# Block transposes on VectorE, masked head sums and a dense self product in a two-layer perceiver kernel

## The chip, the cores and the metric

The kernel runs on one core of a Trainium2 chip. The metric is the device time of one execution in microseconds (us); the number given is the median of three. Every tensor is 32-bit floating point.

## The reference

The input x holds 64 sequences of 32 tokens with 128 features; ctx holds 64 sequences of 257 tokens with 128 features. Two layers are computed, each of three residual blocks, each of which reads a layer norm without weights:

```
x = x + xattn(layernorm(x), ctx)   # 16 heads of 8: 32 queries, 257 keys; layer 0 with a mask that
                                   # doubles kept scores and sets the others to -1e9
x = x + attn(layernorm(x))         # 16 heads of 8: causal, 32 x 32; layer 0 adds a Pluecker term to
                                   # the logits, layer 1 sets masked logits to -1e10
x = x + ffn(layernorm(x))          # router picks 2 of 8 experts; layer 0: silu(gate) * up, 256 wide,
                                   # layer 1: relu, 512 wide, with biases
```

## The kernel before, in words

**Jobs.** Four sequences (GB = 4) make a job: 128 token rows, one per partition. There are 16 groups and two layers, so 32 jobs (`JOBS`, job n = 16 * layer + group). Three streams (`STREAMS`) hold buffers of their own, job n uses stream n % 3, and so up to three jobs are under way.

**Cross attention.** For a job, TensorE projects keys (`kproj`) and values (`vproj`, `kvtail` for the 257th key), ACT and VectorE empty the banks. The layer norm (`ln`, L1430 to L1432 on VectorE, L976 and L978 on GpSimd; then `lnT`, L1437 on VectorE, L1114 on TensorE, L1294 on ScalarE) gives queries (`qproj`), which GpSimd spreads with zeros (`bq`, L1000) so that one product serves four heads. Scores are 16 products of 128 rows (four heads by 32 queries) by 257 keys per job (`scores`, L1128); `soft` finds the maximum (VectorE, L1449 or L1453) and the exponentials with their sums (ScalarE, L1303 or L1306). `ptrans` turns the weights 128 x 128 at a time on TensorE (L1135), ScalarE copies them (L1314), and `pv` (L1148) multiplies with the values. The product has a row per value feature and a column per (sequence, head in its quartet, query), and only a quarter of it is wanted.

Three steps finish it. `tailV`: GpSimd copies the weight of the 257th key 32 times (L1044), TensorE transposes it (L1158), ScalarE multiplies it by that key's value (L1321), VectorE adds the product of `pv` (L1471). `sel` and `rT`: the reciprocals of the sums (L1458), spread on GpSimd with a mask (L1007) and transposed on TensorE (L1165). `norm`: VectorE multiplies the two (L1485) and GpSimd adds the four head places in two steps (L1031, L1034). `oproj` (L1171, L1490) projects and adds the residual.

**Self attention.** `qk`, `kself`, `vself` project, with the values as 32 x 32 blocks (L1184, copied by L1347). `lines` to `jlines` form the Pluecker term in layer 0 (VectorE L1495 to L1505, a power on GpSimd L1014). `sscore` makes the logits (L1210), masks them (L1516, in layer 1 also L1521), takes the maximum (L1525), subtracts it on GpSimd (L1025), exponentials on ScalarE (L1357). `snorm` sums and inverts (L1462, L1464) and scales the weights on GpSimd (L1038). `sptrans` transposes them on TensorE (L1216) and copies them on ScalarE (L1360). `spv` multiplies with the values in 16 products of 32 x 32 tiles (L1227). `norm` and `oproj` follow as before, with a fixed mask in place of the reciprocals.

**Experts.** After `route`, the groups of a layer are worked in parts (`PARTS`). A sparse part sorts its tokens by expert, scatters them to memory (`scat`, L1052), reads tiles of 128 rows, runs each through one expert (`tT`, `tup` L1260, `tdown` L1268) and gathers the results (`gath`, L1062; `mix`, L1657). It has 2 tiles per group and 7 more. A dense part is one group run through all 8 experts from its own rows (8 tiles, no scatter or gather). Before, layer 1 has parts of 8, 5, 1, 1 and 1 groups.

**Order.** Each engine runs a fixed list. `build_order` makes the lists with a greedy planner over the costs of `step_parts`, the starting times in `FIRST`, eight PSUM banks, and priorities (`BONUS`, `WHEN`, `WHEN_PART`, `LAG_TILE`). The queues are in order: an instruction that waits holds all behind it on its engine. SyncE issues nearly all transfers; at its start it clears the rows in memory for the scatter with two transfers of 1.47 MB.

## Time and profile before

| | |
|---|---|
| three runs | 951.41, 956.71, 950.03 us; median 951.41 |
| profiled execution | span 952.7 us, 28854 instructions; no time beside the span is listed for it |
| busy share | TensorE 90%, ScalarE 74%, VectorE 72%, GpSimd 59% |
| chain that ended last | TensorE 48%, VectorE 14%, GpSimd 13%, ScalarE 11%, issue 7%, transfers 5% |
| moved | 112.46 MB, mean 118 GB/s |

The first and the last instruction of the profiled execution bound its span. The span lies between the fastest and the slowest of the three runs. A busy share is a mean over stages. The groups of instructions give the union of their time as busy time and the mean length of one; matmuls overlap, so the time for which one occupies TensorE is read from the pace of a run of them, not from its length.

### The profile page before, as it was taken

The page shows a single profiled execution, that of the slowest core. Times are in us where ns is not written, and L with a number is a line of the kernel's source. Part 1 is how long each engine was busy: PE and PEld are TensorE (multiplying, and loading weights), DVE is VectorE, ACT ScalarE, POOL GpSimd, SP SyncE. Part 2 cuts the span into 40 slices and gives each one's busy share as a digit, 9 for nine tenths or more (in the row PEclk, how much of TensorE's full clock was granted, in tenths as well). Part 3 has the DMA queues.
Part 4 walks back from the last instruction along what each step waited for, and adds up shares of the span by engine and source line. Part 5 has one row for each costly group of instructions (what it writes and reads, how often), then busy time and mean ns, then how long its engine had stood idle before and what let it go on. Part 6 is the DMA issues. An engine that isn't in the chain of part 4 may idle for free.

```text
span 952.7 us, 28854 instructions
## 1 busy us (share of the span) xinstructions
PE 858.1 (90%) x9934; PEld 694.0 (73%) x9934; DVE 689.3 (72%) x2333; ACT 708.2 (74%) x2309; POOL 566.5 (59%) x755
## 2 busy tenths in 40 slices
PE   6986999999888898998988899988889999999997
PEld 4665676667666777776766788766666888888887
DVE  3856777777777757877785677888785866755785
ACT  4975889899888657687889577888889785676422
POOL 5567666666688534587668623676578444653540
PEclk9999899999999999999999999999999999999999
DMA  8744111111142463231022176120041355788786
GB/s 242 232 118 124 40 46 46 47 48 50 48 141 68 115 183 110 79 90 38 24 69 98 43 230 177 49 74 27 24 167 36 108 153 160 239 239 250 217 285 188
DMA packets 73230, 112.46 MB, mean 118 GB/s; under 512 B 9024, under 2 KB 52672, under 8 KB 72960
## 3 DMA queue, kind: packets, MB, share of 16 engines
q1 hardware_dynamic: 69376, 103.01, 36.6%
q0 software_dynamic: 3712, 7.61, 2.8%
q8 instruction: 83, 1.36, 0.6%
q14 instruction: 59, 0.48, 0.2%
HBM read 95.36 MB, written 15.22 MB: 116 GB/s over the span
## 4 chain that ended last, share of the span: by engine, by line
PE 48%; DVE 14%; POOL 13%; ACT 11%; issue 7%; DMA 5%; SPq 1%; POOLq 0%; DVEq 0%; ACTq 0%
PE bank L1260 8%; PE bank L1268 7%; PE bank L1135 5%; PE bank L1128 4%; PE bank L1148 4%; PE bank L1210 4%; ACT P L1303 3%; POOL rows L1052 3%; PE bank L1102 3%; PE bank L1095 2%; PE bank L1227 2%; ACT P L1306 2%; ACT PT L1314 2%; POOL lrn L1014 2%; POOL rstd L978 1%
## 5 line engine op out<-in xcount | busy, mean ns | idle before, releaser
L1314 ACT COPY PT<-bank 128x512 f32<-128x512 f32 x256 | 155.8, 615 | 15.3 <-PE bank L1135 14.0
L1135 PE MATMUL bank<-cst,P 128*128 128x128 f32 x1024 | 154.2, 280 | 9.6 <-ACT P L1306 3.5
L1303 ACT ACTIVATE P<-P,nmax 128x257 f32<-128x257 f32 x256 | 133.1, 523 | 25.3 <-DVE nmax L1449 25.3
L1306 ACT ACTIVATE P<-bank,nmax 128x257 f32<-128x257 f32 x256 | 128.4, 511 | 28.0 <-DVE nmax L1453 27.6
L1135 PEld LDWEIGHTS bank<-cst,P 128*128 128x128 f32 x1024 | 115.9, 143 | 42.7 <-issue 21.4
L1449 DVE CUSTOM_DVE_ANT_0 P<-bank,maskb 128x257 f32<-128x257 f32 x256 | 111.4, 476 | 7.8 <-PE bank L1128 7.3
L1128 PE MATMUL bank<-KT,spread 32*128 32x257 f32 x1024 | 92.7, 432 | 22.9 <-ACT P L1306 5.2
L1453 DVE TENSOR_REDUCE nmax<-bank 128x1 f32<-128x257 f32 x256 | 96.0, 413 | 14.0 <-PE bank L1128 13.8
L1268 PE MATMUL bank<-blob,hT 128*128 128x128 f32 x696 | 96.9, 281 | 5.1 <-DVE hT L1627 3.0
L1260 PE MATMUL bank<-xgT,blob 128*128 128x128 f32 x688 | 90.6, 278 | 5.0 <-issue 4.0
L1268 PEld LDWEIGHTS bank<-blob,hT 128*128 128x128 f32 x696 | 85.4, 192 | 12.4 <-issue 9.2
L1000 POOL TENSOR_TENSOR spread<-qs,cst 128x512 f32<-128x512 f32 x64 | 67.0, 1047 | 39.3 <-ACT qs L1327 27.2
L1260 PEld LDWEIGHTS bank<-xgT,blob 128*128 128x128 f32 x688 | 82.6, 192 | 8.7 <-issue 7.3
L1031 POOL TENSOR_TENSOR On<-On 128x256 f32<-128x256 f32 x64 | 46.8, 732 | 67.3 <-DVE On L1485 66.8
L1095 PE MATMUL bank<-ctxT,wsq 128*128 128x512 f32 x128 | 67.7, 626 | 12.2 <-DMA ctxT<-ctx_in 7.4
L1062 POOL DMA_INDIRECT yb<-made,row x58 | 57.4, 990 | 32.9 <-issue 13.0
L1128 PEld LDWEIGHTS bank<-KT,spread 32*128 32x128 f32 x1024 | 42.3, 185 | 46.0 <-issue 31.4
L1052 POOL DMA_INDIRECT rows<-xnall,row x58 | 59.0, 1018 | 19.1 <-issue 16.1
L1148 PE MATMUL bank<-PT,V 128*32 128x128 f32 x2048 | 69.9, 278 | 0.4 <-ACT PT L1314 0.3
L1102 PE MATMUL bank<-wsq,ctxT 128*128 128x128 f32 x512 | 66.8, 279 | 0.3 <-ACT xgT L1369 0.2
L1380 ACT ACTIVATE hT<-bank,blob 128x128 f32<-128x128 f32 x128 | 36.9, 382 | 37.4 <-PE bank L1260 37.0
L1102 PEld LDWEIGHTS bank<-wsq,ctxT 128*128 128x128 f32 x512 | 61.0, 192 | 2.8 <-issue 1.8
(155 smaller groups left out, 2108.3 us busy)
## 6 DMA issues: line engine op xcount, KB each, us to landing
blob<-blob_in SPq DMA_DIRECT2D x64, 578.0 KB, 4.8
blob<-blob_in SPq DMA_DIRECT2D x46, 384.0 KB, 3.7
ctxT<-ctx_in SPq DMA_DIRECT2D x32, 514.0 KB, 3.7
maskb<-bias SPq DMA_DIRECT2D x52, 129.0 KB, 2.8
xg<-rows SPq DMA_DIRECT2D x86, 64.0 KB
made<-yt SPq DMA_DIRECT2D x86, 64.0 KB, 3.3
rows<-xg SPq DMA_DIRECT2D x2, 1472.0 KB, 13.7
bias<-hT SPq DMA_DIRECT2D x13, 129.0 KB, 2.6
```

The costliest lines, as they stand in the source:

```text
L1052: pool.indirect_dma_start(out=rows_d[p % 2], out_offset=bass.IndirectOffsetOnAxis(ap=row[p][:, k:k + 1], axis=0), in_=xnall[:, g, :], in_o ...
L1102: ins = nc.tensor.matmul(ps[:, k * 128:k * 128 + 128], ctxT[s][:, a:a + 128], w(f"v{l}"), start=True, stop=True)
L1128: nc.tensor.matmul(bank[bank_of[step, g]][:, 0:SK], BQ[s][rows, m, :, :], KT[s][rows, m, :], start=True, stop=True, tile_position=(32 * g, ...
L1135: ins = nc.tensor.transpose(ps[:, k * 128:k * 128 + 128], P[s][:, 2 * m + k // 2, (k % 2) * 128:(k % 2) * 128 + 128], ident)
L1148: ins = nc.tensor.matmul(ps[32 * g:32 * g + 32, 128 * b:128 * b + 128], V[s][:, 2 * b + k, 32 * g:32 * g + 32], PT[:, place_of[n, b][0], ( ...
L1260: ins = nc.tensor.matmul(ps[:, k * 128:k * 128 + 128], blob[q % NW][:, k * 128:k * 128 + 128], tokens, start=True, stop=True)
L1268: ins = nc.tensor.matmul(ps[:, 0:128], hT[:, q % NH, k * 128:k * 128 + 128], blob[q % NW][:, 512 + 128 * k:640 + 128 * k], start=(k == 0), ...
L1303: nc.scalar.activation(P[s][:, m, :], P[s][:, m, :], ACT.Exp, bias=nmax[s][:, m:m + 1], scale=-1.0, accum_out=sums[s][:, m:m + 1]).then_in ...
L1306: nc.scalar.activation(P[s][:, m, :], ps[:, 0:SK], ACT.Exp, bias=nmax[s][:, m:m + 1], accum_out=sums[s][:, m:m + 1]).then_inc(exp_done[s], 1)
L1314: nc.scalar.copy(PT[:, where, m % 2 * 512:m % 2 * 512 + 512], ps[:, :]).then_inc(pt_done[s], 1)
L1449: nc.vector.tensor_tensor_reduce(P[s][:, m, :], ps[:, 0:SK], mbias[s][:, b, :], mscale[s][:, b:b + 1], LOWEST, ALU.add, ALU.min, nmax[s][: ...
L1453: nc.vector.tensor_reduce(nmax[s][:, m:m + 1], ps[:, 0:SK], X, ALU.max, negate=True).then_inc(max_done[s], 1)
```

## The change

- `tailV`, `rT` and the TensorE part of `sptrans` go. `sel` makes, on VectorE, the reciprocals and two transposes in blocks of 32 x 32 (`weight`: the 257th weight, `inverse`: the reciprocals), each repeated 8 times; GpSimd multiplies `weight` by the value (`tailp`).
- The value columns are permuted on the host (`vo`), so that a head's place is found by the column mask `head_j`. `pv` reads the weights in another order. `norm` is now five VectorE instructions: the four places added with masks, straight from PSUM, then the product with `inverse`.
- `sptrans` is a block transpose on VectorE of unscaled weights; `snorm` sums, inverts and transposes the reciprocals, and `norm` applies them. `spv` is four products of 128 x 128 with a block-diagonal value tile `VB`, which ScalarE fills in four copies.
- The normalisation in `lnT` moves from VectorE to GpSimd, and so do the four products of `lines`. The mask of layer 1 becomes one minimum.
- The parts of layer 1 are 9, 5, 1 and 1 groups. Rows are cleared in four transfers placed by the planner. The planner's costs and priorities are new.

In the order of the cuts below: the parts, the planner's costs, `lnT` on GpSimd (its VectorE instruction goes), `rT` on TensorE (`tailV` and `sptrans` had four such transposes each), `spv`, `vself`, `sel`, `sptrans`, the places 1 to 3 of `norm` (place 0 is alike and adds `tailp`), and the mask of layer 1.

```diff
-PARTS = ((0, 0, 8, False), (0, 8, 16, False), (1, 0, 8, False), (1, 8, 13, False), (1, 13, 14, True), (1, 14, 15, True), (1, 15, 16, True))
+PARTS = ((0, 0, 8, False), (0, 8, 16, False), (1, 0, 9, False), (1, 9, 14, False), (1, 14, 15, True), (1, 15, 16, True))
...
-        "tailV": ((POOL, .58), (PE, 4 * TR + .02), (VACT, 1.04), (DVE, .61)),
-        "sel": ((DVE, .17), (POOL, 1.02)), "rT": ((PE, 4 * TR + .02),), "norm": ((DVE, .6), (POOL, 1.32)),
+        "sel": ((DVE, .62), (POOL, .45)), "norm": ((DVE, 1.3),),
...
-        "snorm": ((DVE, .89), (POOL, 1.05)), "sptrans": ((PE, 4 * TR + .03), (VACT, .47)), "spv": ((PE, .92),),
+        "snorm": ((DVE, 1.15),), "sptrans": ((DVE, .62),), "spv": ((PE, 4 * MM),), "zero": ((SP, 2.4),),
...
+                elif kind == "lnT":
+                    nc.gpsimd.tensor_scalar(xnall[:, g, :] if m == 2 else xn[s][:, :], xall[:, g, :], mv[s][:, 0:1], rstd[s][:, 0:1],
+                                            ALU.subtract, ALU.mult).then_inc(xn_done[s], 1)
...
-                    for b in range(GB):
-                        ins = nc.tensor.transpose(
-                            ps[:, 128 * b:128 * b + 128],
-                            wsel[s][:, NGR * b:NGR * b + NGR, :, :], ident)
...
                     for b in range(GB):
-                        for g in range(NGR):
-                            rows = slice(32 * g, 32 * g + 32)
-                            ins = nc.tensor.matmul(ps[rows, 128 * b:128 * b + 128], VS[s][rows, b, :],
-                                                   sS[s][rows, 4 * b:4 * b + 4, :], start=True, stop=True,
-                                                   tile_position=(32 * g, 32 * g))
+                        ins = nc.tensor.matmul(ps[:, 128 * b:128 * b + 128], VB[s][:, b, :], sS[s][:, 4 * b:4 * b + 4, :],
+                                               start=True, stop=True)
...
-                    nc.scalar.copy(VS[s], ps[:, 0:128].rearrange("p (b f) -> p b f", b=GB)).then_inc(vs_done[s], 1)
+                    for j in range(J):
+                        rows = slice(32 * j, 32 * j + 32)
+                        ins = nc.scalar.copy(VB[s][rows, :, rows], ps[rows, 0:128].rearrange("p (b f) -> p b f", b=GB))
...
+                    nc.vector.transpose(weight[s], P[s][:, :, KM].unsqueeze(2).broadcast_to((128, U, DH))).then_inc(sel_step[s], 1)
+                    nc.vector.transpose(inverse[s], rsum[s][:, :].unsqueeze(2).broadcast_to((128, U, DH))).then_inc(sel_step[s], 1)
...
+                    nc.vector.transpose(sS[s][:, :, :], sP[s][:, :, :]).then_inc(selfT_done[s], 1)
...
+                    for g in range(1, NGR):
+                        nc.vector.scalar_tensor_tensor(On[s], products[:, :, g, :], own[:, g:g + 1], On[s], ALU.mult,
+                                                       ALU.add).then_inc(on_done[s], 1)
+                    nc.vector.tensor_tensor(On[s], On[s], inverse[s], ALU.mult).then_inc(on_done[s], 1)
...
-                    if l:
-                        nc.vector.tensor_tensor(sS[s][:, :, :], sS[s][:, :, :],
-                                                c("causal1").unsqueeze(1).broadcast_to((128, U, S)),
-                                                ALU.add).then_inc(soft[s], 1)
```

## Rows read from the trace of the kernel before

**Rows 1.** The page: busy time by engine, its share of the span, instructions.
```profile
PE 858.1 (90%) x9934; PEld 694.0 (73%) x9934; DVE 689.3 (72%) x2333; ACT 708.2 (74%) x2309; POOL 566.5 (59%) x755
```

**Rows 2.** Windows: length, then busy us (count) by engine, clock, DMA share, GB/s.
```profile
0.00:100.00 100.00, 78.20 (x792) 57.29 (x792) 59.99 (x218) 69.40 (x209) 63.55 (x82) 0.95 0.61 173
100.00:230.00 130.00, 118.63 (x1459) 89.86 (x1456) 99.97 (x382) 117.25 (x378) 84.26 (x112) 1.00 0.17 48
...
800.00:850.00 50.00, 48.08 (x462) 43.31 (x462) 34.66 (x123) 32.38 (x118) 29.94 (x38) 1.00 0.75 225
...
925.00:953.00 28.00, 22.14 (x184) 20.98 (x184) 14.98 (x51) 6.86 (x24) 0.00 (x0) 1.00 0.65 210
90.00:95.00 5.00, 2.05 (x17) 1.22 (x17) 4.69 (x14) 1.21 (x5) 3.61 (x5) 0.90 0.48 139
95.00:100.00 5.00, 5.00 (x49) 3.36 (x49) 3.65 (x17) 3.81 (x13) 3.49 (x6) 0.50 0.15 54
```

**Rows 3.** Groups of instructions, TensorE: busy, mean ns; idle before, releaser.
```profile
L1227 PE MATMUL bank<-P 32*32 32x128 f32 x1024 | 37.1, 285 | 1.4 <-issue 1.4
L1216 PE MATMUL bank<-cst,P 128*128 128x128 f32 x128 | 21.2, 291 | 3.8 <-POOL P L1038 2.9 <-DVE nmax L1449 0.8
L1158 PE MATMUL bank<-cst,tails 128*128 128x128 f32 x128 | 19.5, 275 | 1.3 <-POOL tails L1044 0.9 <-ACT P L1335 0.4
```

**Rows 4.** The chain that ended last, pieces from 878 us: start, us, what.
```profile
878.79 0.44 PE bank L1158 x4
...
893.24 0.89 PE bank L1260 x8
...
905.82 1.01 PE bank L1227 x32
```

**Rows 5.** Groups of instructions, ScalarE.
```profile
L1321 ACT ACTIVATE On<-bank,vt 128x128 f32<-128x128 f32 x128 | 37.2, 391 | 13.0 <-PE bank L1158 12.7
L1360 ACT COPY P<-bank 128x512 f32<-128x512 f32 x32 | 18.9, 592 | 8.4 <-PE bank L1216 8.2
L1347 ACT COPY P<-bank 128x128 f32<-128x128 f32 x32 | 9.3, 291 | 2.3 <-PE bank L1184 2.2
```

**Rows 6.** Groups of instructions, VectorE.
```profile
L1437 DVE TENSOR_SCALAR xn<-xall,mv,rstd 128x128 f32<-128x128 f32 x64 | 26.2, 411 | 8.7 <-POOL rstd L978 6.9 <-ACT xnT L1294 0.9 <-issue 0.3
L1657 DVE SCALAR_TENSOR_TENSOR xall<-yb,share,xall 128x128 f32<-128x128 f32 x58 | 24.3, 419 | 8.3 <-DMA yb<-made,row 4.9
L1471 DVE TENSOR_TENSOR On<-bank,On 128x512 f32<-128x512 f32 x32 | 22.0, 689 | 15.9 <-PE bank L1148 11.9 <-ACT On L1321 3.8
L1485 DVE TENSOR_TENSOR On<-bank,cst 128x512 f32<-128x512 f32 x32 | 22.0, 688 | 13.2 <-PE bank L1227 12.8
...
L1490 DVE TENSOR_TENSOR xall<-bank,xpb 128x128 f32<-128x128 f32 x64 | 18.3, 286 | 14.2 <-PE bank L1171 13.8
...
L1498 DVE TENSOR_TENSOR P<-P 128x96 f32<-128x96 f32 x16 | 11.7, 733 | 0.6
```

**Rows 7.** Groups of instructions, GpSimd.
```profile
L1031 POOL TENSOR_TENSOR On<-On 128x256 f32<-128x256 f32 x64 | 46.8, 732 | 67.3 <-DVE On L1485 66.8
...
L1038 POOL TENSOR_TENSOR P<-P,rsum 128x512 f32<-128x512 f32 x32 | 33.6, 1050 | 27.2 <-DVE rsum L1464 27.2
...
L992 POOL TENSOR_TENSOR xpb<-xall,bo 128x128 f32<-128x128 f32 x64 | 29.3, 460 | 16.8 <-DVE xall L1490 16.5
```

**Rows 8.** The timeline from 102 us: start, us, engine, line, operation.
```profile
102.55 0.26 DVE L1498 TENSOR_TENSOR P<-P 128x96 f32<-128x96 f32 x1
...
103.16 1.04 POOL L1000 TENSOR_TENSOR spread<-qs,cst 128x512 f32<-128x512 f32 x1 [0.92 <-ACT qs L1327]
...
103.42 0.81 DVE L1505 TENSOR_SCALAR lss<-lss 128x16 f32<-128x16 f32 x1
```

**Rows 9.** The page, DMA issues: count, KB each, median us to landing.
```profile
blob<-blob_in SPq DMA_DIRECT2D x64, 578.0 KB, 4.8
...
rows<-xg SPq DMA_DIRECT2D x2, 1472.0 KB, 13.7
```

More of the change, by code:

```diff
@@ L45 @@
 NJ = 2 * NG
+NZ = 4
 JOBS = [(l, g) for l in range(2) for g in range(NG)]
@@ L101 @@
 MM, TR = 0.227, 0.1125
-TILED = {"scores": 1, "pv": 2, "vself": 2, "spv": 3}
+TILED = {"scores": 1, "pv": 2, "vself": 2}
 SWITCH = 0.1
@@ L191, in attention @@
             add("bo", 0, 0)
+            for k in range(NZ):
+                add("zero", 0, k)
         if again:
@@ L235, in attention @@
                     add("lines", n, 0, ("lnT", n, 1, VACT))
-                    add("linesN", n, 0, ("lines", n, 0, DVE))
+                    add("linesN", n, 0, ("lines", n, 0, POOL))
                     add("linesU", n, 0, ("linesN", n, 0, POOL))
@@ L241, in attention @@
                     *([] if l else [("linesT", n, 0, POOL), ("jlines", n, 0, VACT)]))
+                add("sptrans", n, 0, ("sscore", n, 0, VACT))
                 add("snorm", n, 0, ("sscore", n, 0, VACT))
-                add("sptrans", n, 0, ("snorm", n, 0, POOL))
-                add("spv", n, 0, ("sptrans", n, 0, VACT), ("vself", n, 0, VACT))
-            add("norm", n, m, *([("spv", n, 0, PE)] if m else [("rT", n, 0, PE), ("tailV", n, 0, DVE)]))
-            add("oproj", n, m, ("norm", n, m, POOL), dve=[("xpb", n, m, POOL)])
+                add("spv", n, 0, ("sptrans", n, 0, DVE), ("vself", n, 0, VACT))
+            add("norm", n, m, *([("spv", n, 0, PE), ("snorm", n, 0, DVE)] if m else [("pv", n, PAIRS - 1, PE), ("sel", n, 0, POOL)]))
+            add("oproj", n, m, ("norm", n, m, DVE), dve=[("xpb", n, m, POOL)])
             add("ln", n, m + 1, ("oproj", n, m, DVE))
@@ L429, in problem @@
         elif kind == "norm" and e == DVE:
-            frees[k] = number["spv" if m else "rT", n, 0, PE]
+            frees[k] = number["spv" if m else "pv", n, 0, PE]
         elif kind == "kself":
             frees[k] = number["qk", n, 0, PE]
-        elif kind == "tailV" and e == DVE:
-            frees[k] = number["pv", n, 0, PE]
         elif (kind in FREED and e == FREED[kind] and (kind, e) != ("lnT", DVE)) or (
@@ L900, in _ @@
                     load_ctx(n)
+                elif kind == "zero":
+                    a, b = [TMAX * (m // 2 + k) // (NZ // 2) for k in range(2)]
+                    sp.dma_start(rows_d[m % 2][128 * a:128 * b, :].rearrange("(t p) d -> p t d", p=128),
+                                 xg[:, 0, :].unsqueeze(1).broadcast_to((128, b - a, 128))).then_inc(rows_clear, 16)
                 elif kind == "maskin":
@@ L1212, in _ @@
                     ins.then_inc(full, 1)
-                elif kind == "sptrans":
-                    pe.wait_ge(self_pool[s], at(i, 2, 2))
-                    for b in range(GB):
-                        ins = nc.tensor.transpose(ps[:, 128 * b:128 * b + 128], sP[s][:, 4 * b:4 * b + 4, :],
-                                                  ident)
-                    ins.then_inc(full, 1)
                 elif kind == "spv":
@@ L1354, in _ @@
                 elif kind == "sscore":
-                    act.wait_ge(self_pool[s], at(i, 2, 1))
+                    act.wait_ge(self_pool[s], at(i, 1, 1))
                     nc.scalar.activation(sP[s][:, :, :], sS[s][:, :, :], ACT.Exp).then_inc(self_act[s], 1)
-                elif kind == "sptrans":
-                    wait_full(act, step)
-                    nc.scalar.copy(sS[s][:, :, :], ps[:, :]).then_inc(self_act[s], 1)
                 elif kind == "route":
```

345 lines of the change are left out of this document (149 added, 196 removed).

## The prediction, made before the changed kernel was run

> **What bounds the kernel now.** I began with the page's busy times [rows 1]: TensorE is busy for 858.1 of 952.7 us, 90%, the others for 59 to 74%. A share is a mean, so I went on to the windows by stage [rows 2]. From 100 to 230 us only attention runs, and two engines are near full: TensorE 118.6 of 130 us (91%), ScalarE 117.3 (90%), VectorE 100.0 (77%). From 800 to 850 us most work is expert tiles, and TensorE stands alone at 96%. The first 100 us, with transfers at 61% of their engines' time, leave TensorE idle for 22 us, and the last 28 us for 6 us. So TensorE is the first bound, in attention with ScalarE close behind. A busy TensorE also hides slack, since instructions overlap; what one costs is read from the pace in the chain of waits [rows 4]: four transposes in 0.44 us, 0.11 us each; eight passes of 128 columns in 0.89 us, 0.111 each (a product takes two); 32 tiled passes of the self product in 1.01 us.
>
> The sum is made against the profiled span of 952.7 us. Nothing is listed around it, and the median of the runs, 951.4 us, is 1.3 us below; I take 1.3 off at the end.
>
> **TensorE's terms.** Twelve transposes per job go: four each of `tailV`, `rT` and `sptrans`. 12 x 0.11 x 32 = 42.2 us by pace [rows 4]; by busy time one such group holds 19.5 to 21.2 us [rows 3], three of them some 61 us, which includes the drain behind each burst. The self product goes from 1.01 us to four products, 8 x 0.111 = 0.89 us: 0.12 x 32 = 3.8 us [rows 3, 4]. `pv` has the same passes in another order; I cost it at nothing, between nothing and, if reading groups of 32 columns were as slow as a fresh start, some 0.2 us a job.
>
> The parts of layer 1 had 23 + 17 + 8 + 8 + 8 = 64 tiles and get 25 + 17 + 8 + 8 = 58. A tile has 16 passes, 16 x 0.111 = 1.78 us: 6 x 1.78 = 10.7 us, less 0.2 us for two more transposes of rows. The six weight loads of 578 KB that go [rows 9] are 3.5 MB in a stage that moves 210 to 225 GB/s [rows 2], 15 us of its transfers, so the tiles are not held by them instead. Two more scatters and two more gathers lie on GpSimd, which does nothing in the last 28 us and is at 60% from 800 us on [rows 2]: no cost. TensorE's sum is 42.2 + 3.8 + 10.5 = 56.5 us.
>
> **ScalarE.** `tailV` (37.2 us busy) and the copy of `sptrans` (18.9) go. `vself` becomes four copies instead of one. One took 0.291 us [rows 5]; three more by that are 0.87 us a job, 28 us. The new ones are of 32 partitions; between nothing and 28 us, and I take 28, since the fixed part rules such short copies. So ScalarE is relieved of at least 28 us, 0.9 us a job, to 680 us, against TensorE's 1.4 us a job in attention.
>
> **VectorE.** Out: `tailV` 22.0 and two products of `norm`, 22.0 each; the normalisation, 96 x 0.411 = 39.5; the second mask of layer 1, 16 x 0.69 = 11.0; four products of `lines`, 64 at between 0.26 (one that found its way free) and 0.733 us (the mean of L1498), 17 to 47, I take 30 [rows 6, 8]. Together 146. In: `norm`, 64 times four masked passes and a product. A pass of 128 columns out of PSUM with a second tensor took 0.286 us, one with a per-partition scalar 0.419 [rows 6]; I take 0.35 in between, 64 x (4 x 0.35 + 0.29) = 108 us. The planner has 1.3 us for what I make 1.7. The block transposes are in no row. A pass of the same shape is the nearest: 0.286 us for 128 columns, 0.689 for 512 [rows 6], which gives 96 x 0.286 + 32 x 0.689 = 49.5 us. Below, nothing at all; above, if each queued as L1498 did and the long ones took a GpSimd pass of that shape, 1.05 us [rows 6, 7], 104 us. I take 50, the rows of the same shape. In all +158 - 146 = +12, less some 6 for the tiles: VectorE goes from 689 to about 695 us, 77% of 897. It stays under TensorE, but its cover shrinks.
>
> The page "VectorE: DVE Perf Modes" of the Trainium skill, section "The three transpose paths", gives 311 ns for a block transpose of 128 x 128 in 16 bits; 96 of these are 30 us, an estimate by it, 2.5 us above my share for the short ones. The same page, "Rules for kernel authors", tells one to minimise the count of chained operations, which speaks against a sum in five steps in place of two.
>
> **GpSimd.** Out: the copy for `tailV` and the spread of `sel` (each at most a pass of 512, 33.6), the two sums of `norm` (46.8 and about 29 at 0.46), the scaling of `snorm` (33.6) [rows 7]. In: 96 normalisations, 64 products of `lines` and 32 of `sel`, 192 x 0.46 = 88 us. The normalisation has two scalars; 0.46 to 0.73 us bounds it [rows 7]. GpSimd ends near 478 to 505 us, with slack everywhere. Queued behind a normalisation that waits for its variance are the spreads that the next scores need (`bq`); it waits 0.05 to 0.3 us longer than on VectorE (0.411 against 0.46 to 0.73), three times per job, beside two other jobs: nothing on the sum.
>
> The Trainium skill, "GPSIMD Engine Reference", section "Performance versus the Vector engine", has elementwise work on GpSimd at about twice VectorE's time; the rows have 0.460 against 0.286 us, 1.6 times. By that rule the move loses, as it would if GpSimd were the bound; its share of 59% says it is not.
>
> **Waits.** GpSimd stood idle 66.8 us for VectorE's product in `norm`, and L1038 27.2 us for the reciprocals [rows 7]: these round trips go. TensorE waited for L1038 2.9 us and for the copy of the 257th weights 0.9 [rows 3]. The self chain loses a GpSimd pass (1.05), a transpose and a copy (0.59) and gains 0.69 on VectorE [rows 5 to 7]. What is late next is VectorE's queue. The new priorities I can't cost from rows.
>
> **Start.** The two clears of 1.47 MB took 13.7 us each to land [rows 9] in the first 100 us; spread out, they free the loads of the first jobs. Between 0 and 3 us, I take 1.
>
> **Sum.** 952.7 - 56.5 - 1 = 895.2, less 1.3 to the median: 894. In attention ScalarE, at 90%, gives back less than TensorE: where both bind, 0.9 us a job in place of 1.4, a loss of 0.5 x 32 = 16 us if everywhere; attention without tiles is about a third of the run, so I add 5. Forecast: 899 us.
>
> **Rivals.**
> - *Idle time shrinks too.* TensorE's idle 94.6 us [rows 1] has waits that the shorter chains remove. With a quarter of it gone, 899 - 24 = 875 us. For it: the 94 us of GpSimd waits above. Against: of TensorE's own waits only some 4 us name a removed step [rows 3].
> - *ScalarE binds in attention.* The gain is 28 us there, plus 10.5 for the tiles and 1: 952.7 - 39.5 - 1.3 = 912 us. For it: 90% against 91% [rows 2].
> - *VectorE becomes a second bound.* It has 5 more new short instructions on each `norm` and waits in its queue. With transposes at their upper bound (+54 us) and masked passes at 0.419 (+18), it is at 767 us, 85% of 899, near what ScalarE shows in attention. Half of that excess is then seen: 899 + 36 = 935 us.
> - *VectorE queues behind GpSimd: slower.* L1505, a pass over 16 columns, held VectorE from 103.42 to 104.23 us and ended with GpSimd's L1000, at 104.20 [rows 8]. If each of the 14 new VectorE instructions per job (10 of `norm`, 4 transposes) paid 0.47 us (0.733 less 0.26, rows 6, 8), that is 6.6 us a job, 211 us; VectorE would be at 906 us, and at 95% use the kernel at 954 and more; I say 960 us. It decides from where VectorE passes TensorE's 802 us, 3.3 us a job. Against it: L1471 and L1485, with one operand in PSUM, show means of 0.689 and 0.688 [rows 6], with no such queueing in them, and eight of the 14 are of that kind. The "GPSIMD Engine Reference", section "Specifications", has the interface shared where a VectorE instruction has two inputs in SBUF or runs in a 2-port mode; by that rule the eight go free, as the rows have it.
> - *No effect.* The order stalls by itself and takes the gain: 950 us.
>
> One more cost lies inside the range. The clock was 0.50 from 95 to 100 us, after 5 us in which TensorE was busy for 2.05 [rows 2]: the lower of its two levels, 1.2 GHz. A less loaded TensorE may meet this more often; each such stretch costs about 2.5 us.
>
> **Chances.** Forecast 0.45, idle shrinks 0.20, ScalarE 0.17, VectorE a second bound 0.08, no effect 0.05, slower 0.05. The range reaches from 872 (the second case, a little past it) to 925, between the third and fourth: it leaves out the last two, most of VectorE's and the ends of the second, 0.2 in all. A measurement of this kernel tells about 1% (9.5 us) from no change. Faster by more than that: 0.90; within: 0.05; slower: 0.05.
>
> **What would show it.** TensorE's instructions fall by 384 + 768 + 96 - 2 = 1246; its busy time is near 800 us at 89%. L1158, L1165 and L1216 have no successors. ScalarE is near 680 us, its four value copies near 0.29 each; if they are far less, that term was too dear. VectorE's masked passes stand at 0.35 and its short transposes near 0.29; if the window of the first attention jobs has VectorE above 88%, the fourth case is true. GpSimd is near 490 us. The forecast is wrong if TensorE's share falls below 86% with no engine above it, for then waits, not work, set the time.

## The result and the profile after

The changed kernel takes 948.27 us (median of 20 runs, 940.12 to 953.33) against 951.05 us for the kernel before on the same chips (20 runs, 947.58 to 957.23). The ratio is 0.9962, with a 95% interval of 0.9944 to 0.9979. The forecast was 899 us, in a range of 872 to 925. Of some 52 us, 3 came.

The first part of the page of the kernel after gives the span and, by engine, busy us, share and instructions.

```profile
span 950.2 us, 26375 instructions
PE 840.6 (88%) x8688; PEld 666.2 (70%) x8688; DVE 684.9 (72%) x2485; ACT 682.4 (72%) x2235; POOL 521.1 (55%) x730
PEclk9997899799979999989888999999899999999999
```

Against [rows 1] TensorE has 1246 instructions fewer, exactly as forecast, and ScalarE is 26 us lighter. But TensorE's busy time fell by 17.5 us, not by some 58, and its idle time rose from 94.6 to 109.6 us. No other engine is above it. Two windows of the kernel after (length, busy us (count) of TensorE, its weight loads, VectorE, ScalarE and GpSimd, granted clock, transfers' share, GB/s) say where.

```profile
100.00:230.00 130.00, 117.57 (x1278) 88.41 (x1277) 96.32 (x386) 112.16 (x361) 75.22 (x113) 0.95 0.17 47
...
400.00:600.00 200.00, 176.73 (x1813) 139.69 (x1802) 146.07 (x492) 141.91 (x462) 105.66 (x149) 0.92 0.30 90
```

From 100 to 230 us TensorE issued 181 instructions fewer than in [rows 2] and was busy for nearly the same time (117.6 us against 118.6). Its clock was 0.95 there, 1.00 before; from 400 to 600 us it was 0.92. Over the run the clock averages 0.953, against 0.987 for the profiled run before. The shortfall of the clock is (1 - 0.953) x 950.2 = 44.6 us against (1 - 0.987) x 952.7 = 12.4, 32 us more. Only where TensorE was busy is that time lost to work; taken in windows of 5 us, the shortfall times the busy share adds up to 39 against 10 us, 28 more. With 15 us of new idle time and the 2.5 us by which the profiled span is shorter, that is 46 of the 56.5 us that the forecast took out of TensorE's work. So most of the freed time shows up again as gaps, and as work at a lower clock behind them. This says where the time went, not why.

One such place, in five windows of 5 us of the kernel after (same columns):

```profile
160.00:165.00 5.00, 3.04 (x48) 2.10 (x47) 2.77 (x8) 4.17 (x14) 4.11 (x8) 1.00 0.02 3
165.00:170.00 5.00, 4.00 (x23) 2.15 (x23) 4.21 (x18) 2.26 (x9) 3.42 (x3) 0.54 0.00 0
170.00:175.00 5.00, 4.76 (x26) 3.71 (x30) 3.33 (x19) 4.26 (x15) 3.87 (x6) 0.50 0.01 2
175.00:180.00 5.00, 5.00 (x32) 4.35 (x29) 3.01 (x14) 3.05 (x13) 0.00 (x0) 0.59 0.00 0
180.00:185.00 5.00, 5.00 (x57) 2.86 (x55) 4.03 (x13) 5.00 (x19) 2.05 (x2) 1.00 0.42 107
```

TensorE was busy for 3.04 of 5 us, then ran near 0.5 (1.2 GHz) for about 15 us, getting through 23 to 32 instructions in 5 us instead of 57, and looks fully busy at the end of it.

The chain of work that ended last has TensorE at 36%, where the kernel before had 48%:

```profile
PE 36%; DVE 19%; POOL 13%; ACT 13%; issue 10%; DMA 7%; SPq 1%; POOLq 0%; DVEq 0%; ACTq 0%
```

The groups of instructions of the kernel after that answer to the priced ones (busy, mean ns | idle before, releaser):

```profile
L1442 DVE SCALAR_TENSOR_TENSOR heads<-bank,cst,heads 128x128 f32<-128x128 f32 x192 | 67.3, 351 | 6.8
L1449 DVE TENSOR_TENSOR heads<-heads 128x128 f32<-128x128 f32 x64 | 21.3, 334 | 7.0 <-DVE heads L1442 0.5
L1415 DVE STREAM_TRANSPOSE P<-P 128x512 f32<-128x512 f32 x32 | 22.0, 688 | 0.8 <-ACT P L1312 0.7
L1409 DVE STREAM_TRANSPOSE heads<-P 128x128 f32<-128x128 f32 x32 | 8.1, 252 | 0.0
L1423 DVE STREAM_TRANSPOSE heads<-rsum 128x128 f32<-128x128 f32 x32 | 10.0, 312 | 1.1
L1301 ACT COPY VB<-bank 32x128 f32<-32x128 f32 x128 | 32.5, 254 | 2.5 <-PE bank L1153 1.3
L970 POOL TENSOR_SCALAR xn<-xall,mv,rstd 128x128 f32<-128x128 f32 x64 | 51.1, 800 | 3.6
```

The masked passes and the transposes are where they were put. The normalisation on GpSimd is not: 0.80 us, outside the bounds of 0.46 to 0.73. The waits of the kernel after (us in total, times, longest) show whom it keeps.

```profile
PE bank L1098 <- POOL xn L970: 14.1, 20, 1.9
PE bank L1140 <- DVE heads L1449: 9.8, 20, 1.4
```

These are TensorE's waits for the normalised rows and for the last product of `norm`, ahead of `oproj`. Of the steps that the change removed, [rows 3] had waits of 2.9 and 0.9 us.

### The profile page after: what moved, and what is told of

Same layout as the page of the kernel before. It is cut to its first block, busy times and chain, and to the rows that moved or that the text cites. A ratio compares the mean times of both kernels' runs of the same rounds, so it can differ in the third digit from the quotient of the medians.

```text
span 950.2 us, 26375 instructions
## 1 busy us (share of the span) xinstructions
PE 840.6 (88%) x8688; PEld 666.2 (70%) x8688; DVE 684.9 (72%) x2485; ACT 682.4 (72%) x2235; POOL 521.1 (55%) x730
## 4 chain that ended last, share of the span: by engine, by line
PE 36%; DVE 19%; POOL 13%; ACT 13%; issue 10%; DMA 7%; SPq 1%; POOLq 0%; DVEq 0%; ACTq 0%
PE bank L1220 5%; PE bank L1119 5%; DVE heads L1442 4%; PE bank L1228 4%; PE bank L1112 3%; PE bank L1179 3%; PE bank L1132 3%; POOL rows L1036 3%; DMA yb<-made,row 3%; ACT P L1263 3%; ACT PT L1274 3%; PE bank L1079 2%; ACT P L1266 2%; POOL rstd L963 2%; POOL xn L970 2%
## 5 line engine op out<-in xcount | busy, mean ns | idle before, releaser
L1274 ACT COPY PT<-bank 128x512 f32<-128x512 f32 x256 | 151.0, 595 | 35.9 <-PE bank L1119 35.1
L1119 PE MATMUL bank<-cst,P 128*128 128x128 f32 x1024 | 161.8, 291 | 9.2 <-ACT P L1266 2.8
L1119 PEld LDWEIGHTS bank<-cst,P 128*128 128x128 f32 x1024 | 122.3, 149 | 40.3 <-issue 18.9
L1266 ACT ACTIVATE P<-bank,nmax 128x257 f32<-128x257 f32 x256 | 123.7, 492 | 32.5 <-DVE nmax L1401 32.2
L1112 PE MATMUL bank<-KT,spread 32*128 32x257 f32 x1024 | 98.1, 454 | 20.5 <-ACT PT L1274 5.1
L1228 PE MATMUL bank<-blob,hT 128*128 128x128 f32 x648 | 88.9, 280 | 5.2 <-DVE hT L1577 4.8
L1228 PEld LDWEIGHTS bank<-blob,hT 128*128 128x128 f32 x648 | 78.8, 191 | 11.2 <-issue 7.8
L984 POOL TENSOR_TENSOR xpb<-xall,bo 128x128 f32<-128x128 f32 x64 | 29.1, 456 | 103.7 <-DVE xall L1453 100.8
L1442 DVE SCALAR_TENSOR_TENSOR heads<-bank,cst,heads 128x128 f32<-128x128 f32 x192 | 67.3, 351 | 6.8
L1132 PEld LDWEIGHTS bank<-PT,V 128*32 128x32 f32 x2048 | 54.7, 114 | 18.2 <-ACT PT L1274 8.7
```

Source lines behind the costliest of these rows:

```text
L1112: nc.tensor.matmul(bank[bank_of[step, g]][:, 0:SK], BQ[s][rows, m, :, :], KT[s][rows, m, :], start=True, stop=True, tile_position=(32 * g, ...
L1119: ins = nc.tensor.transpose(ps[:, k * 128:k * 128 + 128], P[s][:, 2 * m + k // 2, (k % 2) * 128:(k % 2) * 128 + 128], ident)
L1132: ins = nc.tensor.matmul(ps[32 * g:32 * g + 32, 128 * b:128 * b + 128], V[s][:, 2 * b + k, 32 * g:32 * g + 32], PTH[:, place_of[n, b][0], ...
L1228: ins = nc.tensor.matmul(ps[:, 0:128], hT[:, q % NH, k * 128:k * 128 + 128], blob[q % NW][:, 512 + 128 * k:640 + 128 * k], start=(k == 0), ...
L1266: nc.scalar.activation(P[s][:, m, :], ps[:, 0:SK], ACT.Exp, bias=nmax[s][:, m:m + 1], accum_out=sums[s][:, m:m + 1]).then_inc(exp_done[s], 1)
L1274: nc.scalar.copy(PT[:, where, m % 2 * 512:m % 2 * 512 + 512], ps[:, :]).then_inc(pt_done[s], 1)
```

## The experiments

Edits are against the kernel after where the label begins with a, against the kernel before where it begins with b. Each was timed beside the kernel before; "ratio" is the time over that of the kernel before, with its 95% interval in brackets. Differences from the kernel after are between medians of different rounds, in which the kernel before had medians from 949.17 to 951.95 us; where it matters, the difference of the ratios (0.9962 is the kernel after) is given too.

**Normalisation back on VectorE** (`a_ln_on_vector`): the `lnT` block moves from GpSimd's loop to VectorE's, at the place in the list that its start gives it.

```diff
-        orders[names[x][3]].append(names[x][:3])
+        orders[DVE if names[x][0] == "lnT" and names[x][3] == POOL else names[x][3]].append(names[x][:3])
...
```

> The changed kernel with its planner's order, and only the normalisation itself (96 instructions) issued by VectorE again, at the place in VectorE's list that its planned start gives. On GpSimd it took 0.80 us, on VectorE before 0.41, and TensorE waited 16 us for it in the changed kernel. Theory L (the late layer norm is the largest part of the lost gain): 15 to 30 us faster than the changed kernel, 920 to 933 us, and the granted clock rises above 0.97 since those gaps go. Theory N (VectorE's queue is the late one): 96 more instructions on VectorE cost as much as they free, 940 to 955 us. Theory O (the order as a whole, not one operation): within 8 us of 948.

Measured: 949.32 us, ratio to before 0.9995 (0.9966 to 1.0023). The busy line of its page:

```profile
PE 832.6 (88%) x8688; PEld 662.2 (70%) x8688; DVE 707.9 (75%) x2581; ACT 681.0 (72%) x2235; POOL 444.1 (47%) x634
```

and its wait for the rows:

```profile
PE bank L1091 <- DVE xn L1384: 19.2, 19, 2.1
```

GpSimd lost 77 us of work, VectorE took 23, and the time stayed within 3 us. TensorE's wait changed its name from GpSimd to VectorE and grew from 14.1 to 19.2 us. So the 0.80 us is a price wrongly put, but not where the forecast was lost.

**What a microsecond of TensorE costs** (`a_idle12`, `b_idle12`): four overwritten transposes at each `lnT`, ahead of its wait, in the kernel after and in the kernel before. 12 x 0.11 x 32 = 42 us of work each, as much as the change took off in transposes, though at another place in the job: the removed ones stood in `tailV`, `rT` and `sptrans`.

```diff
                 elif kind == "lnT":
+                    for _ in range(4):
+                        nc.tensor.transpose(ps[:, 0:128], ident, ident)
                     pe.wait_ge(xn_done[s], at(i, 3, m + 1))
```

> The changed kernel with 12 more TensorE transposes per job, whose result is overwritten: four after the bank is free and before the wait for the normalised rows, at each of the three layer norms of a job. They put 42 us of TensorE work back. Theory W (TensorE's work sets the time one for one): 985 to 993 us. Theory C (the removed work mostly left stretches in which the clock was granted at half, and other waits set the time): the passes lie in waits and keep the clock up, granted clock 0.975 or more, 940 to 962 us. In between, 965 to 980 us, the share tells how far TensorE's work counts.

> The kernel before with the same 12 more transposes per job, 42 us of TensorE work. The forecast took a microsecond of TensorE's work as a microsecond of time. Theory W: 951 + 42 = 990 to 996 us. Theory O (latency and the order set a good part, so that work counts for a half or less): 955 to 975 us.

Measured: after with them 954.21 us, ratio 1.0024 (0.9989 to 1.0058), 6 us above the kernel after: 0.14 us per us of work. Before with them 969.99 us, ratio 1.0209 (1.0157 to 1.0261), +21 us: 0.5 per us. So even in the kernel before, TensorE's work was worth half of what the sum had put, when added. In the kernel after it is nearly free, and the clock of the profiled run rose from 0.953 to 0.971 (means over all runs: 0.962 and 0.977). The chain of the kernel before with the added transposes:

```profile
PE 59%; DVE 13%; ACT 8%; POOL 7%; DMA 6%; issue 6%; SPq 2%; POOLq 0%; DVEq 0%; ACTq 0%
```

TensorE stood on it for 48% before. A price near one half is what such a chain suggests.

**What the three further masked passes cost** (`a_one_place`): `norm` multiplies only the first place of each head group; places 1 to 3, 192 passes, are left out.

```diff
...
-                    for g in range(1, NGR):
-                        dve.wait_ge(on_done[s], k + g)
-                        nc.vector.scalar_tensor_tensor(On[s], products[:, :, g, :], own[:, g:g + 1], On[s], ALU.mult,
-                                                       ALU.add).then_inc(on_done[s], 1)
...
```

> The changed kernel with the masked sum of the head places cut to the first place; the other three are left out, 192 VectorE instructions of 0.35 us, 67 us of VectorE's time and 1.1 us less in each of 64 chains to the output projection. Everything else as it is. Theory N (the five-step sum in VectorE's queue is what took the gain): 25 us or more faster than the changed kernel, 925 us or less. Theory C/L: VectorE at 72% has room, only the latency counts, 0 to 15 us faster, 933 to 948 us.

Measured: 921.24 us, ratio 0.9690 (0.9637 to 0.9742), 27 us under the kernel after (26 by the ratios) for 67 us of passes. Per microsecond that is 0.4, against 0.14 for TensorE's added work: VectorE at 72% is dearer here than TensorE at 88%.

```profile
PE 816.8 (89%) x8688; PEld 654.4 (71%) x8688; DVE 627.0 (68%) x2293; ACT 678.8 (74%) x2235; POOL 521.4 (57%) x730
```

TensorE issued the same 8688 instructions here as in the kernel after and was busy for 23.8 us less; the clock was 0.970.

**Chain or queue** (`a_places_late`): the same three passes go behind the product of `norm`, into a tile that nobody reads. They hold VectorE's queue and the bank as long, but `oproj` no longer waits for them.

```diff
...
                     nc.vector.tensor_tensor(On[s], On[s], inverse[s], ALU.mult).then_inc(on_done[s], 1)
+                    for g in range(1, NGR):
+                        if norm_at[n, m] or g > 1:
+                            dve.wait_ge(extra, 3 * norm_at[n, m] + g - 1)
+                        nc.vector.scalar_tensor_tensor(unused[:, :, :], products[:, :, g, :], own[:, g:g + 1], unused[:, :, :], ALU.mult,
+                                                       ALU.add).then_inc(extra, 1)
```

> The changed kernel with as many VectorE instructions as it has, but the masked sums of the places 1 to 3 are issued behind the product that the output projection waits for, and their result is used by nothing (the output leaves these places out). So VectorE's work is that of the changed kernel and the chain to the projection is that of the run with one place. Theory Q (the 67 us in VectorE's in-order queue took the time): near the changed kernel, 940 to 950 us. Theory S (the longer chain took it): near the run with one place, 918 to 930 us.

Measured: 940.23 us, ratio 0.9896 (0.9865 to 0.9926). Of the 27 us, 8 (6 by the ratios) are the chain from `norm` to `oproj` and 19 are the load on the queue or the bank held longer, which this run does not tell apart: 0.28 us per us of passes.

**The same passes in the kernel before** (`b_three_before`, `b_three_behind`): 192 unused masked passes ahead of `norm`'s product, or behind it.

```diff
...
+                    for g in range(3):
+                        if norm_at[n, m] or g:
+                            dve.wait_ge(extra, 3 * norm_at[n, m] + g)
+                        nc.vector.scalar_tensor_tensor(unused[:, :], ps[:, 128 * g:128 * g + 128], c("head_j")[:, g:g + 1], unused[:, :],
+                                                       ALU.mult, ALU.add).then_inc(extra, 1)
...
```

> The kernel before with three masked passes of 128 columns out of PSUM, as the changed kernel's sum has them, ahead of the product in each of its 64 head sums; their result is used by nothing, the product waits for them. 67 us more work on VectorE and 1.1 us more in each chain. If the kernel before is as touchy as the changed one (which gained 27 us by leaving them out): 970 to 980 us. If VectorE at 72% had room for them, as the forecast took it: 951 to 960 us.

> The same three passes in the kernel before, behind the product, so that only VectorE's queue and the PSUM bank are held longer. Theory Q: the same time as with them ahead, within 5 us. Theory S: 951 to 960 us, at least 10 us less than with them ahead.

Measured: ahead 1011.67 us, ratio 1.0645 (1.0600 to 1.0689), +61 us; behind 992.56 us, ratio 1.0415 (1.0361 to 1.0469), +42 us. The passes, by the group of the first of the two kernels:

```profile
L1493 DVE SCALAR_TENSOR_TENSOR unused<-bank,cst,unused 128x128 f32<-128x128 f32 x192 | 67.1, 349 | 22.9 <-PE bank L1230 15.1 <-PE bank L1168 2.1
```

67.1 us put on an engine with a share of 72% cost 0.9 and 0.6 us each, more than twice the price in the kernel after. Both times lie above all that were expected; putting the passes behind the product saved 19 us, where one of the two theories had at least 10. That adding to a queue laid out without the work costs more than taking work away returns would fit; the two prices are from different kernels, so it isn't shown.

**The tiles alone** (`b_parts`): parts of 9, 5, 1 and 1 groups in the kernel before, with the planner's priorities searched anew, since the list of steps changes.

```diff
-PARTS = ((0, 0, 8, False), (0, 8, 16, False), (1, 0, 8, False), (1, 8, 13, False), (1, 13, 14, True), (1, 14, 15, True), (1, 15, 16, True))
+PARTS = ((0, 0, 8, False), (0, 8, 16, False), (1, 0, 9, False), (1, 9, 14, False), (1, 14, 15, True), (1, 15, 16, True))
...
```

> The kernel before with the expert parts of layer 1 as 9, 5, 1 and 1 groups and nothing else of the change; the planner's priorities are searched anew for it, since those of before give it no order. Six tiles less, 10.7 us of TensorE's work, and 3.5 MB less of weights. The forecast: 938 to 943 us. Theory W in the measured form (TensorE's work counts for a half in the kernel before): 944 to 949 us. Theory O (the order counts for more than this): anywhere from 935 to 965 us, since every priority has moved.

Measured: 951.86 us, ratio 1.0026 (1.0000 to 1.0052). Six tiles fewer returned nothing in this order. The forecast's 938 to 943 and the 944 to 949 at half price are missed; the wide range of the third case, in which the order counts for more, holds. The plan is new as a whole, so the price of the tiles can't be told from that of the order (see `b_new_order`).

**The transposes alone** (`b_fewer_transposes`): one of the four transposes of `tailV`, `rT` and `sptrans` is left; the kernel leaves out the other three of each, whose places in the bank keep what the bank held. Order and waits are the same. 9 x 0.11 x 32 = 31.7 us of TensorE's work go.

```diff
-                    for b in range(GB):
+                    for b in range(1):
                         ins = nc.tensor.transpose(ps[:, 128 * b:128 * b + 128],
...
```

> The kernel before with one of four TensorE transposes in each of tailV, rT and sptrans; the other three sequences are left out and keep what the bank held. Nine transposes a job less, 31.7 us of TensorE's work; the order, the copies and all of VectorE's and ScalarE's work stay. This is the forecast's main term alone. Forecast (one for one): 919 us. Measured form (adding 42 us cost 20): 936 us. Theory O (in a given order removed work leaves gaps, as it did in the changed kernel, where 42 us count for 6): 945 to 951 us, and the granted clock falls below 0.98.

Measured: 948.25 us, ratio 0.9967 (0.9938 to 0.9997): 3 us for 31.7, or 0.1 per us.

```profile
PE 837.5 (88%) x9646; PEld 667.2 (70%) x9646; DVE 690.6 (73%) x2333; ACT 705.3 (75%) x2309; POOL 564.7 (60%) x755
```

This is the purest form of the forecast's main term, nothing else having changed. TensorE's busy time fell by 20.6 us, the profiled span by 6.3, and the clock from a mean of 0.985 for the kernel before in the same rounds to 0.975. TensorE's part of the chain shrank from 48% to 40%, and ScalarE's grew from 11% to 15%, so the price of 0.1 is also far below TensorE's share of the chain:

```profile
PE 40%; ACT 15%; DVE 15%; POOL 14%; issue 8%; DMA 6%; SPq 2%; POOLq 0%; DVEq 0%; ACTq 0%
```

**A plan that knows the costs** (`a_replanned`): the planner gets what was measured, and its priorities are searched anew. Besides those shown, `sel`, `snorm` and `sptrans` are raised too.

```diff
-        "lnT": ((POOL, .45), ...
+        "lnT": ((POOL, .84), ...
-        ... "norm": ((DVE, 1.3),),
+        ... "norm": ((DVE, 1.9),),
-        "vself": ((PE, .32), (VACT, .55)), ...
+        "vself": ((PE, .37), (VACT, 1.03)), ...
```

> The changed kernel, instruction for instruction, with another order: the planner is told the measured costs (the five-step sum 1.9 us for 1.3, the normalisation 0.84 for 0.45, the four value copies 1.03 for 0.55, the sums of the self weights 1.3 for 1.15, the block transposes 0.8 for 0.62 and 0.7 for 0.62), and its priorities are searched anew from the changed kernel's. Theory P (the wrong costs made an order whose gaps took the gain): 915 to 935 us. Theory Q (VectorE's added work has to be paid whatever the order): 940 to 955 us.

Measured: 949.16 us, ratio 0.9991 (0.9958 to 1.0024). One search with the right costs found nothing better, so nothing shows that the wrong costs in the planner ate the gain.

**A new plan without the transposes, and its control** (`b_fewer_replanned`, `b_new_order`): the forecast had all engines fill the room that TensorE gives. In `b_fewer_transposes` the old order might have kept them from it. So the shortened kernel was planned anew with its lower costs; the control is the kernel before, unchanged but for priorities searched in the same way (`BONUS`, `WHEN` and the like, lists of numbers).

> The kernel before without nine of its TensorE transposes a job (31.7 us of TensorE's work, the bank keeping old sequences), as in the run with fewer transposes, but with the planner told of the shorter steps and its priorities searched anew. Theory O-fixed (removed work gives nothing only because the list was made for the longer steps): 920 to 935 us. Theory E (TensorE's work is not what sets the time in this kernel, in any list of this kind): 940 to 955 us, no different from the control by more than 8 us.

> Control: the kernel before, all its work and costs as they were, with priorities searched anew by the same search. It shows what another order does by itself: 945 to 958 us if orders of equal plan run alike; more than 10 us off 951 would mean that the order alone can hide the effects told apart here.

Measured: 963.27 us, ratio 1.0101 (1.0054 to 1.0149), and control 947.36 us, ratio 0.9967 (0.9945 to 0.9989). With 31.7 us less to do, the new plan is 16 us slower than the control, and outside both expectations. So this search did not turn the freed TensorE time into a shorter run. It also shows how much the order alone does: two searches of one kind ended 5 us below and 11 us above the kernel before (951.95 us in these rounds), the lighter kernel above. A single plan can't price a change of this size.

**What ScalarE costs** (`a_half_copies`): the copy of the transposed weights takes 256 of 512 columns, from the second use of a buffer on. The kernel leaves out the other half, which keeps old weights.

```diff
-                    nc.scalar.copy(PT[:, where, m % 2 * 512:m % 2 * 512 + 512], ps[:, :]).then_inc(pt_done[s], 1)
+                    wide = 256 if holder else 512
+                    nc.scalar.copy(PT[:, where, m % 2 * 512:m % 2 * 512 + wide], ps[:, 0:wide]).then_inc(pt_done[s], 1)
```

> The changed kernel with ScalarE's copy of the transposed weights cut from 512 to 256 columns (all but the first use of each buffer; the other half keeps old weights, so the sums over the keys leave half of the new ones out). About 0.21 us off each of some 246 copies, 50 us of ScalarE's work, and as much off each chain from the scores to the value product. Theory Q (VectorE's queue is what counts, ScalarE as little as TensorE): 940 to 948 us. Theory E (no engine is the bound; every engine's work counts for a third or so in these lists, TensorE's for least): 925 to 938 us. If ScalarE had been the bound in attention: below 920 us.

Measured: 940.83 us, ratio 0.9925 (0.9894 to 0.9956), 7.4 us under the kernel after for the 44.6 us by which ScalarE's busy time fell, 0.17 per us; by the ratios, 0.9925 against 0.9962, it is 3.5 us, 0.08 per us. The group of the copies, busy and mean:

```profile
L1275 ACT COPY PT<-bank 128x256 f32<-128x256 f32 x246 | 92.2, 376 | 39.5 <-PE bank L1119 37.7
```

**A version built on these prices** (`a_sum_on_tensor`, `a_sum_ln_on_vector`): if VectorE is dear and TensorE nearly free, the sum over the four places belongs on TensorE. GpSimd writes the reciprocals multiplied with the mask, VectorE makes one product of 512 columns, and `oproj` accumulates four products in PSUM (five with the tail) instead of one. The second also has the normalisation on VectorE. The first is planned anew with measured costs; the second keeps that order.

```diff
...
-                    nc.tensor.matmul(ps[:, 0:128], On[s], w(OUT[2 * l + m]), start=True,
-                                     stop=True).then_inc(full, 1)
+                    if m == 0:
+                        pe.wait_ge(tail_done[s], at(i, 2, 2))
+                        nc.tensor.matmul(ps[:, 0:128], tailp[s], w(OUT[2 * l]), start=True, stop=False)
+                    pe.wait_ge(on_done[s], at(i, 2, m + 1))
+                    for k in range(NGR):
+                        ins = nc.tensor.matmul(ps[:, 0:128], On4[s][:, k, :, :], w(OUT[2 * l + m]), start=(m == 1 and k == 0),
+                                               stop=(k == NGR - 1))
+                    ins.then_inc(full, 1)
...
+                    nc.vector.tensor_tensor(On4[s].rearrange("p g b s -> p b g s"), products, BQ[s], ALU.mult).then_inc(on_done[s], 1)
...
```

> A version drawn from the experiments: the head sum moves from VectorE to TensorE, whose work counts for least. GpSimd multiplies the reciprocals by the place mask (1.04 us, in the spare time of its engine, and 0.4 us more for the 257th key), VectorE multiplies the product by that in one pass of 512 columns (0.69 us for the five steps' 1.9), and the output projection adds the four places as an accumulation of four products, five for the cross attention. VectorE 77 us less, TensorE 50 us more, GpSimd some 70 us more; the planner is told the measured costs and its priorities are searched anew. With the measured prices (VectorE 0.3 to 0.4, TensorE 0.14, in the changed kernel): 948 - 27 + 7 = 928 us, 920 to 938. Theory P-late (GpSimd's mask comes late in the self chain and takes it back): 945 us or more.

> The version with the head sum on TensorE, and the normalisation issued by VectorE, at the place that its planned start on GpSimd gives, all other lists unchanged. VectorE is now at 68% and GpSimd at 64%, and TensorE waited 9.5 us for GpSimd's normalised rows. If GpSimd's 0.80 us are late where VectorE has room: 922 to 931 us. If only VectorE's queue counts (38 us more work at 0.3): 940 to 948 us. If it is as neutral as in the changed kernel: 931 to 940 us.

Measured: 935.31 us, ratio 0.9873 (0.9797 to 0.9949), and 935.12 us, ratio 0.9835 (0.9797 to 0.9872). Their medians are 13 us under that of the kernel after; by the ratios it is 8 and 12 us, and the interval of the first just touches that of the kernel after. Both are faster than the kernel before. The second's busy line:

```profile
PE 849.1 (91%) x9136; PEld 695.6 (75%) x9136; DVE 661.6 (71%) x2325; ACT 680.4 (73%) x2235; POOL 522.3 (56%) x730
```

TensorE has 448 instructions more than in the kernel after, and the time is shorter. VectorE's busy time fell from 684.9 to 637.3 us in the first, and to 661.6 in the second. Against each other the two share an order and can't be told apart in time, so the engine of the normalisation again makes no clear difference. Their gain on the kernel after comes with a new plan, and plans alone were 5 us below and 11 above; it fits the prices but doesn't prove them.

## Why the prediction was wrong

The step that failed is the first of the sum: "TensorE's terms ... 56.5 us", taken from the span microsecond for microsecond. The work did go, instruction for instruction. But a microsecond of it was worth 0.1 us when removed from the kernel before (31.7 us of transposes gave 3, between 0 and 6 by the interval), and 0.14 when added to the kernel after. The term was mis-sized some tenfold: at that price 42.2 us of transposes are worth some 4, and the 10.7 us of tiles gave nothing in the one order in which they were tried. That is enough for the whole miss: with 4 in place of 56.5 the prediction's own sum would stand at some 946 us, or 951 with the 5 us that it added for ScalarE. The step that led there is in the first paragraph: a share of 90%, and a stage with 96%, were read as "first bound". The chain in the profile before, with TensorE at 48%, already spoke against pricing its work one for one.

Of the signs that the prediction named, TensorE's busy time near 800 us did not come: it is 840.6. But its share stayed at 88%, above the 86% that was to mark the forecast as wrong; that sign failed, since the busy time had stretched along.

There was a sign against the failed step in the rows. Weight loads stood at 73% [rows 1], level with VectorE and ScalarE. The Trainium skill, "Perfetto Trace Analysis", section "Identifying the Most-Contended Engine", holds matmul busy time to be a bad measure of headroom because matmuls are pipelined, and judges TensorE by its weight loads' busy share among others. By that rule three engines stood within two points of each other in the kernel before, and TensorE was no clear bound. The prices above agree so far. The same section of the Trainium skill takes the engine with the highest figure for the most contended; that would be ScalarE at 74%, whose price of 0.1 to 0.2 in the kernel after is below VectorE's 0.3 to 0.4, so there the measurement decides.

**VectorE.** The durations held: 0.351 us for a masked pass where I took 0.35, 0.334 for the product where I took 0.29, 0.25 to 0.31 for the short transposes and 0.688 for the long one; its total was 684.9 against 695. The reason given for putting it at nothing, a share of 77% at most, does not hold: at 72% three of the four passes carry 27 us of the kernel's time, 19 with the queue and the bank and 8 with the chain. But these are prices of the passes alone. The change took as much off VectorE as it put on, its total fell by 4 us, and the way through `norm` did not get longer either: five steps of together 4 x 0.351 + 0.334 = 1.74 us stand where one pass of VectorE and two of GpSimd took 0.69 + 0.73 + 0.47 = 1.89. The last of these is

```profile
L1034 POOL TENSOR_TENSOR On<-On 128x128 f32<-128x128 f32 x64 | 30.0, 469 | 5.0
```

So on balance VectorE's term was near nothing, as forecast, for another reason than the one given. The third rival is out by its own sign: VectorE was busy for 96.3 of 130 us, 74%, in the window of the first attention jobs, not above 88%. The prediction also cited "VectorE: DVE Perf Modes" of the Trainium skill, section "Rules for kernel authors", for keeping the count of chained operations low; the version with one product in place of five steps is faster than the kernel after, which agrees with it, though that version also has a new plan.

**ScalarE.** 682.4 us against 680, in part by luck: the four value copies took 0.254 each, not 0.291, so `vself` was 5 us too dear, while the total fell by only 26 us where the steps that went and the new copies alone make 33. The 5 us for its binding in attention fell with the rest; at 0.08 to 0.17 us per us, its relief of 26 us is worth 2 to 4.

**GpSimd.** The normalisation took 0.80 us, above the upper bound of 0.73, and 77 us in all where 44 were put; the total is 521 against 478 to 505. It took 1.95 times the 0.411 us of VectorE. The Trainium skill, "GPSIMD Engine Reference", section "Performance versus the Vector engine", has GpSimd slower by 1.96 times for an addition of two tensors of 2048 columns, which I had set aside for a row (1.6 times); the normalisation, another operation on fewer columns, came out near that ratio. "Nothing on the sum" for the move was not contradicted: moving it back changed the time by 1 us, 3 by the ratios.

**Start.** The 1 us for the clears was not tried by itself.

**Waits.** The round trips of `norm` to GpSimd did go. Where removed steps had held TensorE for 3.8 us, it now waits 14.1 us for the normalised rows and 9.8 for the last product of `norm`.

**Clock.** I allowed 2.5 us for each further stretch at the lower level, inside the range. In these two traces 14 stretches, some 89 us in all, stand against 6, some 24 us. What this costs is less sure than the shortfall of the clock suggests. Over the 20 runs of the kernel after, clocks lie between 0.953 and 0.969, and a line through them gives 4.9 us per hundredth (r = -0.72); to 0.987 that would be 12 us from the mean of 0.962. These are correlations: the lower clock comes with gaps, and gaps are themselves lost time. Yet adding TensorE work raised the clock (`a_idle12`) and cost only 6 us for 42, so part of that work may have been paid for by the clock that it kept up.

**Rivals.** What happened is "no effect": "the order stalls by itself and takes the gain". It had a chance of 0.05; the time is right, and that the order is what took the gain isn't shown. That idle shrinks (875) is out, since idle time grew; so is that ScalarE binds in attention (912), as it was busy there for 112.2 of 130 us, less than before, and taking 44.6 us off it gave 4 to 7.

**What stays open.** What does set the time isn't settled. No price is one for one: a microsecond of work is worth 0.1 to 0.4 where it was taken away, 0.14 where it was added to TensorE in the kernel after, and 0.5 (TensorE) to 0.9 (VectorE, ahead of the product) where it was added to the kernel before. GpSimd has no price of its own. TensorE's 0.5 added and 0.1 removed are from the same kernel but from different places in the job, so the place may count as well as the direction. The prices fit three streams of jobs on five lists that are worked strictly in order, in which a step's delay is passed on and an earlier end only opens a gap. This is argued, not shown; I tried no kernel with a fourth stream or with a queue that can pass a waiting step. Nor is it known how much of the 3 us is its new order, as a search alone moved the kernel before by 5 us.

## What to carry over

When several engines stand near each other, a share of 90% on TensorE doesn't price its work: put a known amount in, take a known amount out, in the kernel as it is, and read the price per microsecond before rebuilding anything. Price the less busy engines too; in the kernel after a microsecond taken off VectorE at 72% was worth two to three put on TensorE at 88%. Search a new order for the unchanged kernel as well, and hold a gain against what that alone does. Where work leaves an engine, ask what is there in time to fill the gap; here most of the time came back as idle and as a lower clock.

## What I had not expected of the hardware

- Less work on TensorE came with a lower mean granted clock: 0.987 before and 0.953 after in the profiled runs (0.953 to 0.969 in 20), and 0.971 with 42 us of useless transposes put back. Where nothing but 31.7 us of transposes was taken out (`b_fewer_transposes`), the mean over the runs fell from 0.985 to 0.975. Busy time then misleads: 1246 instructions fewer took only 17.5 us off it.
- A GpSimd `tensor_scalar` with two per-partition scalars over 128 columns took 0.800 us, where its `tensor_tensor` of the same shape took 0.460 [rows 7].
- A VectorE block transpose in fp32 took 0.252 to 0.312 us for 128 columns and 0.688 for 512, about what its plain passes of these shapes take (0.286 and 0.689 [rows 6]).
